# Cross attention on one core: the two key tiles of a slot weighed apart, each behind one score unit

## The chip, the cores and the metric

The kernel runs on one core of a Trainium2 chip. The metric is the device time of one execution in microseconds (us). The five engines of a core run side by side and meet at semaphores: TensorE (PE; its weight loads are shown apart, as PEld), VectorE (DVE), ScalarE (ACT), GpSimd (POOL), and the queue that issues the DMAs (SP).

## What is computed

Eight sequences of 56 tokens with 128 channels go through two layers. Layer 0 is a self attention, a cross attention over 1500 context vectors of 64 channels per sequence (16 heads), two MLPs and a mixture of eight experts; layer 1 is another cross attention over the same context, a self attention and another mixture. The part that matters here is the core of the two cross attentions:

```python
a = softmax(einsum('bhsd,bhtd->bhst', q, k) * D ** (-0.5), axis=-1)   # t: 1500 keys, s: 56 tokens
o = einsum('bhst,bhtd->bhsd', a, v)
```

The key and value projections are folded into the queries and the output, so that for each sequence the kernel multiplies a matrix of 896 columns (16 heads x 56 tokens) with the 1500 x 64 context directly, once for the scores and once to weigh it.

## The kernel before

`cross(call)` of the PE program (call 0 is the cross attention of layer 0, call 1 that of layer 1) handles eight batches. A batch has 12 key tiles of 125 keys, in `KPAIRS = 6` pairs. One pass of the loop `for n in range(KPAIRS * BATCH)` is called a slot here: 48 slots per call, six per batch, numbered 0 to 5 within a batch. In slot n PE does four things:

- **Scores** (line 1798, `score_term`). Two units, `first = 2n+2` and `second = 2n+3`, one for each half of the 896 columns, of the next pair of key tiles. A unit is 3 terms in call 0 (high x low parts of queries and keys: Ql, then Kl, then Kh) and 4 in call 1 (one more that subtracts the row maxima). Each term is two matmuls, for t = 0 and 1. They use the array as two tiles of 64 rows (partitions 0-63 and 64-127) and write two PSUM banks (0 and 1, or 2 and 3), so the two run together. They are in fp32r.
- **Maxima** (line 1768, `max_scores`). Chunks of scores of a later batch, 128 queries x 500 keys (or twice 250), from which DVE takes row maxima (line 1229). `maximum_half(k, t)` issues half t of chunk k; a half uses 64 rows of the array, as a score matmul does, and is put beside one of the other half. Slot n holds chunks 2n and 2n+1. A batch has 11 chunks, numbered m = 0 to 10; `half_slots` starts them three places ahead (`LEAD`), so that chunk m of the next batch stands at place k = m - 3 of this one, and place 8 is empty. The banks come from `MAX_BANKS` in call 0 (4, 5 and 7 in turn) and are 4 and 5 in call 1.
- **Weighing** (line 1818, `weigh(k)`). Key tile k = 2n and 2n+1: the exponentials P of the pair (125 keys x 448 columns, twice) are multiplied by the values of that tile (XX in call 0, craw in call 1). These are plain fp32 matmuls over 125 rows and 64 columns, the two column halves of the array side by side; each instruction runs as two passes, which the trace lists as two LDWEIGHTS and two MATMULs. The sum over the 12 tiles of a batch stands in bank 6. `weigh` waits for both exponentials of the pair (`p_ready`) and, at the head of a batch, for the previous batch's sum to have been moved (`o_moved`).
- **Others**. In call 0 the slots 2 and 4 of a batch begin with transposes of the keys of batch b+2 into bank 7 (line 1709, `key_transposes`); ACT copies them out twice, to Kh and Y (lines 874 and 875, `keys`), and counts `y_ready`. Slot 4 has the transpose of the row maxima (line 1778, `row_maxima`). In call 1 every second slot has `denominators` (line 1830), matmuls on tiles of 32 columns.

ACT takes the exponentials (line 896), one for each unit, when `sc_ps` says that its last term is written; its loop puts `keys(b + 2, 0)` behind the exponential of unit 7 of a batch and `keys(b + 2, 1)` behind that of unit 11. In call 1 POOL adds the exponentials up for the denominators (lines 676 and 680). DVE does, besides the maxima, one division for each batch (line 1254).

The order is written out by hand in each engine's program; nothing reorders it. Before the change a slot reads (a term is a pair of score matmuls):

```
M(2n, 0)  first term 0  M(2n, 1)  first terms 1..  second terms 0..last-1
M(2n+1, 0)  second last term  M(2n+1, 1)  [denominators]  weigh(2n)  weigh(2n+1)
```

A maxima chunk may overwrite its bank only when DVE has read what was there (`max_read`). In bank 7 of call 0 it must also wait until ACT has copied the transposed keys out (`y_ready`), and the first matmul that meets a fresh copy is the first of slot 3 and the first of slot 5:

```python
if max_bank(call, b, m, t) == 7 and (b >= 2 or m >= LEAD):
    at, i = divmod((UNITS * (b - 1) + m - LEAD) // 2, KPAIRS)
    pe.wait_ge(y_ready, min(2 * at + (4 if i < 2 else 5 if i < 4 else 6), 2 * BATCH))
```

Of the kernel before, what the change touches and what calls it, by code (L numbers as in the profile page):

```python
# [5 lines left out]
BATCH, SEQ, C = 8, 56, 128  # L6
# [20 lines left out]
CHUNKS = HQ_TILES + (HQ_TILES + 1) // 2  # L27
UNITS = 2 * KPAIRS
QUARTER = HALF // 2
LEAD = 3  # L30
# [4 lines left out]
def half_slots(k):  # L35

    b, m = divmod(k + LEAD, UNITS)
    return b + 1, m
# [54 lines left out]
def build_program(nc, d, out):  # L93
# [3 lines left out]
    with ExitStack() as ctx:  # L97
# [3 lines left out]
        def sem(name):  # L101
            return ctx.enter_context(nc.semaphore(name))
# [232 lines left out]
        max_read = [sem("max_read_0"), sem("max_read_1")]  # L335
# [22 lines left out]
        def q_half(tile, t, b, h2):  # L358
            return tile[64 * t:64 * t + 64, b, 8 * h2:8 * h2 + 8, :].rearrange("p h q -> p (h q)")
# [1140 lines left out]
        def _(pe):  # L1500
# [199 lines left out]
            def key_transposes(b, c):  # L1700

                pe.wait_ge(xx_ready, b + 1)
                if b or c:
                    pe.wait_ge(y_ready, 2 * b + c)
                if b >= 2:
                    b_, m_ = half_slots(UNITS * (b - 2) + (2, 7)[c])
                    pe.wait_ge(max_read[1], CHUNKS * b_ + m_ + 1)
                for j in range((4, 2)[c]):
                    ins = pe.transpose(PS[:, 7, j * KP:(j + 1) * KP],
                                       XX[:, b % 3, 2 * (4 * c + j):2 * (4 * c + j) + 2, :].rearrange("p t c -> p (t c)"),  # L1710
                                       ident[0:KP, 0:KP])
                ins.then_inc(kt_ps, 1)

            def cross(call):
                TERMS = 3 + call
# [56 lines left out]
                def row_maxima(b):  # L1772
                    g = b + BATCH * call
                    pe.wait_ge(negm_ready, g + 1)
                    if b == 0:
                        for t in range(2):
                            pe.wait_ge(max_read[t], CHUNKS * (g + 1))
                    pe.transpose(PS[0:HQ_TILES, 4, 0:128], negm[:, :], ident[:, :]).then_inc(negT_ps, 1)

                def score_term(u, n, order=(0, 1)):  # L1780

                    b, i, h2 = u // UNITS, u % UNITS // 2, u % 2
                    g = b + BATCH * call
                    if n == 0 and u % UNITS == 0:
                        pe.wait_ge(kl_ready, g + 1)
                        pe.wait_ge(ql0_ready, 2 + call)
                        if b == 0:
                            pe.wait_ge(q_copied, HEADS * (call + 1))
                        else:
                            pe.wait_ge(ql_ready, HEADS * (call + 1))  # L1790
                    if n == 0 and u + UNITS * BATCH * call >= 2:
                        pe.wait_ge(p_ready, u + UNITS * BATCH * call - 1)
                    if u % UNITS == 0 and n == (1, 3)[call]:
                        pe.wait_ge(mrow_loaded, 32 * (g + 1))
                    for t in order:
                        lhs = ((Kh, b % 3), (Kl, b % 2), (Kh, b % 3), None)[n]
                        q = (Ql, Qh, Qh, mrow)[n]
                        ins = pe.matmul(PS[0:KP, 2 * h2 + t, 0:HALF],  # L1798
                                        lhs[0][64 * t:64 * t + 64, lhs[1], i * KP:(i + 1) * KP] if lhs
                                        else one_rows[64 * t:64 * t + 64, :],  # L1800
                                        q_half(q, t, b if lhs else b % 2, h2), start=n == 0, stop=n == TERMS - 1)
                    if n == TERMS - 1:
                        ins.then_inc(sc_ps, 1)
# [5 lines left out]
                def weigh(k):  # L1809
                    b, i, t = k // UNITS, k % UNITS // 2, k % 2  # L1810
                    g = b + BATCH * call
                    if t == 0:
                        pe.wait_ge(p_ready, UNITS * g + 2 * i + 2)
                        if i == 0 and g:
                            pe.wait_ge(o_moved, g)
                    values = XX[:, b % 3, 2 * i + t, :] if call == 0 else craw[:, b * KT + 2 * i + t, :]
                    for h2 in range(2):
                        ins = pe.matmul(PS[64 * h2:64 * h2 + 64, 6, 0:HALF], values, P[:, i % 2, h2, t, :],  # L1818
                                        start=i == 0 and t == 0, stop=i == KPAIRS - 1 and t == 1)
                    if t == 1:  # L1820
                        ins.then_inc(pv_ps, 1)

                def denominators(n):
                    b, i = divmod(n, KPAIRS // 2)
                    pe.wait_ge(pair_added, 3 * n + 3)
                    if i == 0 and b:
                        pe.wait_ge(d_moved, b)
                    for j in range(4):
                        h2, o = j // 2, j % 2 * QUARTER
                        ins = pe.matmul(PS[32 * j:32 * j + 32, 7, 0:QUARTER], ones64[:, 0:32],  # L1830
                                        sums[:, n % 2, h2, o:o + QUARTER], start=i == 0, stop=i == KPAIRS // 2 - 1)
                    ins.then_inc(den_ps, 1)
# [24 lines left out]
                def maximum_half(k, t):  # L1857
                    nb, m = half_slots(k)
                    if nb < BATCH and m < CHUNKS:
                        max_scores(nb, m, t)  # L1860

                for n in range(KPAIRS * BATCH):
                    b, i = divmod(n, KPAIRS)
                    if call == 0 and i in (2, 4) and b + 2 < BATCH:
                        key_transposes(b + 2, (2, 4).index(i))
                    first, second = 2 * n + 2, 2 * n + 3
                    last = n == KPAIRS * BATCH - 1
                    if i == 4 and b + 1 < BATCH:
                        row_maxima(b + 1)
                    maximum_half(2 * n, 0)  # L1870
                    if not last:
                        score_term(first, 0, (1, 0))
                    maximum_half(2 * n, 1)
                    if not last:
                        for j in range(1, TERMS):
                            score_term(first, j)
                        for j in range(TERMS - 1):
                            score_term(second, j)
                    maximum_half(2 * n + 1, 0)
                    if not last:  # L1880
                        score_term(second, TERMS - 1, (1, 0))
                    maximum_half(2 * n + 1, 1)
                    if call == 1 and n >= 3 and n % 2:
                        denominators(n // 2 - 1)
                    weigh(2 * n)
                    weigh(2 * n + 1)
                if call == 1:
                    denominators(KPAIRS * BATCH // 2 - 1)
# [133 lines left out]
            pe.wait_ge(wB_loaded, 8 * 16)  # L2022
            queries(0, wq2, 3 * 16)
            cross(0)
            outputs(0)
            project(lambda c, t: tok(big1[:, c, :], t), lambda c: w_a2[0][:, c * C:(c + 1) * C], 4)
# [10 lines left out]
            pe.wait_ge(moe_read, 1)  # L2037
            queries(1, w_qL1, 7 * 16)
            cross(1)
            outputs(1)  # L2040
            project(lambda c, t: tok(big1[:, c, :], t), lambda c: w_oL1[:, c, :], 8)
# [55 lines left out]
```

## Time and profile before

| | us |
|---|---|
| median of 3 runs | 772.53 |
| lowest and highest of them | 767.98, 774.43 |
| the profiled execution, its own time | 776.85 |
| its span (first to last instruction) | 774.9 |
| loop of call 0 (48 slots) | from about 125 to 298 |
| loop of call 1 (48 slots) | from about 446 to 643 |

The profiled execution is one run of the same program: its span is what the instructions fill, and 1.95 us lie around it. Start times in the rows are us from the start of the span. PE busy is counted from the modelled ends of matmuls, which overlap: two matmuls that run together, or one that starts while the last drains, are not added. So for PE the start times tell more than the busy share.

### The profile page before, as it was taken

Reading aid. Unit: us, or ns where it says so; the run is one execution under the profiler, and the core shown is the slowest. Engines: PE = TensorE matmul, PEld = TensorE weight load, DVE = VectorE, ACT = ScalarE, POOL = GpSimd, SP = SyncE. Lnnn points to the kernel's source line nnn. Section 1 sums busy time; section 2 is a strip of 40 time slices with the busy share of each in tenths; the row PEclk is TensorE's granted clock in tenths of the full one; section 3 lists DMA queues with packets and bytes.
Section 4 is the critical chain, followed back from the end, with each engine's and each line's share of the span. In section 5 each row is a group of like instructions: output and inputs, shape, how many; then the busy total and the mean of one; then the engine's idle time right before and its main releaser. Section 6 shows DMA issues by size and latency. Waiting matters only on the chain.

```text
span 774.9 us, 11851 instructions
## 1 busy us (share of the span) xinstructions
PE 686.1 (89%) x4444; PEld 430.7 (56%) x4444; DVE 486.4 (63%) x1124; ACT 367.0 (47%) x574; POOL 322.5 (42%) x224
## 2 busy tenths in 40 slices
PE   0868689999999997889998999999999996888894
PEld 0455345555555553558995555555555552545794
DVE  7888976566666612578863856665766511556775
ACT  1632384555555553136644845454545452222681
POOL 4132470222112000203752888877887783001372
PEclk9999777999999999989999999999999998897798
DMA  9500200000000012104231000111010001000520
GB/s 247 119 2 2 65 1 1 1 13 14 14 13 13 2 26 82 56 14 164 96 68 41 21 21 1 33 34 34 1 33 14 14 14 54 1 1 14 162 84 12
DMA packets 24938, 31.03 MB, mean 40 GB/s; under 512 B 9122, under 2 KB 15770, under 8 KB 24882
## 3 DMA queue, kind: packets, MB, share of 16 engines
q1 hardware_dynamic: 24882, 30.29, 13.8%
q8 instruction: 35, 0.57, 0.3%
q14 instruction: 21, 0.17, 0.1%
HBM read 29.80 MB, written 0.31 MB: 39 GB/s over the span
## 4 chain that ended last, share of the span: by engine, by line
PE 73%; DVE 20%; ACT 3%; issue 2%; POOL 1%; DMA 1%; SPq 0%; DVEq 0%; ACTq 0%
PE PS L1818 19%; PE PS L1798 17%; PE PS L1768 8%; PE PS L1947 7%; PE PS L1960 5%; DVE mx L1229 3%; PE PS L1531 2%; PE PS L1539 2%; PE PS L1553 2%; DVE outs L1254 2%; PE PS L1609 1%; DVE hat L1073 1%; PE PS L1830 1%; PE PS L1521 1%; PE PS L1913 1%
## 5 line engine op out<-in xcount | busy, mean ns | idle before, releaser
L1229 DVE TENSOR_REDUCE mx<-PS 128x1 f32<-128x500 f32 (+2 forms) x352 | 210.7, 647 | 104.9 <-PE PS L1768 104.7
L896 ACT ACTIVATE P<-PS 125x896 f32<-125x896 f32 x192 | 170.6, 917 | 171.0 <-PE PS L1798 159.1
L1768 PE MATMUL PS<-Kh,Qh 64*128 64x500 f32 (+1 forms) x448 | 124.3, 376 | 5.0 <-DVE mx L1229 2.4
L680 POOL TENSOR_TENSOR sums<-sums,P 125x896 f32<-125x896 f32 x48 | 101.6, 2117 | 35.6 <-ACT P L896 33.7
L1768 PEld LDWEIGHTS PS<-Kh,Qh 64*128 64x128 f32 x448 | 70.4, 193 | 66.4 <-issue 33.4
L1798 PE MATMUL PS<-Ql,Kh 64*125 64x448 f32 x384 | 98.9, 403 | 0.0
L710 POOL TENSOR_TENSOR wl<-we,wh 128x1024 fp32r<-128x1024 f32 (+1 forms) x16 | 30.2, 1894 | 141.4 <-DVE wh L1324 141.4
L1798 PE MATMUL PS<-Qh,Kh 64*125 64x448 f32 x384 | 82.8, 369 | 0.0
L1818 PE MATMUL PS<-P,craw 125*64 125x448 f32 x384 | 82.8, 552 | 0.0
L659 POOL TENSOR_TENSOR Kl<-Y,Kh 128x750 fp32r<-128x750 f32 x16 | 29.1, 1826 | 128.7 <-ACT Y L875 112.8
L1818 PE MATMUL PS<-P,XX 125*64 125x448 f32 x384 | 82.6, 552 | 0.0
L1798 PE MATMUL PS<-Qh,Kl 64*125 64x448 f32 x384 | 79.1, 372 | 0.4 <-DMA Qh<-negT 0.4
L1947 PE MATMUL PS<-xhl,wh 128*128 128x448 f32 x192 | 61.4, 388 | 2.2 <-ACT sg L996 1.4
L1798 PEld LDWEIGHTS PS<-Ql,Kh 64*125 64x125 f32 x384 | 47.8, 185 | 12.8 <-ACT P L896 5.2
L676 POOL TENSOR_TENSOR sums<-P 125x896 f32<-125x896 f32 x24 | 51.5, 2145 | 3.7 <-ACT P L896 3.7
L1798 PEld LDWEIGHTS PS<-Qh,Kh 64*125 64x125 f32 x384 | 46.5, 187 | 2.2
L1798 PEld LDWEIGHTS PS<-Qh,Kl 64*125 64x125 f32 x384 | 44.8, 187 | 2.8 <-DMA Qh<-negT 1.1
L1798 PE MATMUL PS<-mrow,one_rows 64*125 64x448 f32 x192 | 44.0, 366 | 0.0
L1818 PEld LDWEIGHTS PS<-P,craw 125*64 125x64 f32 x384 | 23.3, 136 | 37.1 <-issue 28.2
L1818 PEld LDWEIGHTS PS<-P,XX 125*64 125x64 f32 x384 | 23.4, 136 | 36.1 <-issue 34.2
L1947 PEld LDWEIGHTS PS<-xhl,wh 128*128 128x128 f32 x192 | 38.4, 200 | 7.1 <-ACT sg L996 1.9
L1337 DVE TENSOR_TENSOR al<-PS,ah 128x448 fp32r<-128x448 f32 x64 | 38.2, 617 | 2.0 <-ACT ah L989 0.4
(241 smaller groups left out, 1081.7 us busy)
## 6 DMA issues: line engine op xcount, KB each, us to landing
we<-in_W SPq DMA_DIRECT2D x16, 256.0 KB, 2.9
rden<-inverses SPq DMA_DIRECT2D x28, 112.0 KB, 2.8
Y<-in_ctxT SPq DMA_DIRECT2D x8, 375.0 KB, 3.0
we<-in_gp SPq DMA_DIRECT2D x8, 256.0 KB, 2.7
we<-in_up SPq DMA_DIRECT2D x8, 256.0 KB, 3.0
we<-in_dp SPq DMA_DIRECT2D x8, 256.0 KB, 3.7
craw<-in_ctx SPq DMA_DIRECT2D x1, 2016.0 KB
big<-gates SPq DMA_DIRECT2D x4, 448.0 KB, 4.0
```

Source lines behind the costliest of these rows:

```text
L659: pool.tensor_tensor(Kl[:, b % 2, :], Y[:, b % 2, :], Kh[:, b % 3, :], ALU.subtract).then_inc(kl_ready, 1)
L676: pool.tensor_tensor(sums[:, m % 2], P[:, 0, :, 0, :], P[:, 0, :, 1, :], ALU.add).then_inc(pair_added, 1)
L680: pool.tensor_tensor(sums[:, m % 2], sums[:, m % 2], P[:, 1, :, t, :], ALU.add).then_inc(pair_added, 1)
L710: pool.tensor_tensor(wl[:, e % 2, 0:first], we[:, e % 2, 0:first], wh[:, e % 2, 0:first].bitcast(f32), ALU.subtract).then_inc(up_split, 1)
L896: sc.activation(P[:, n % 2, h2, :, :], PS[0:KP, 2 * h2:2 * h2 + 2, 0:HALF], ACT.Exp, scale=scale) \
L1229: v.tensor_reduce(dst, src, AX.X, ALU.max).then_inc(max_read[t], 1)
L1337: v.tensor_tensor(al[:, e % 2, c, :], PS[:, up_bank(call, c), 0:TOK], ah[:, e % 2, c, :].bitcast(f32), ALU.subtract).then_inc(lo_done, 1)
L1768: ins = pe.matmul(PS[:, max_bank(call, b, m, t), k * n:(k + 1) * n], q[:, r * 128:(r + 1) * 128], Kh[64 * t:64 * t + 64, b % 3, o:o + n], ...
L1798: ins = pe.matmul(PS[0:KP, 2 * h2 + t, 0:HALF], lhs[0][64 * t:64 * t + 64, lhs[1], i * KP:(i + 1) * KP] if lhs else one_rows[64 * t:64 * t ...
L1818: ins = pe.matmul(PS[64 * h2:64 * h2 + 64, 6, 0:HALF], values, P[:, i % 2, h2, t, :], start=i == 0 and t == 0, stop=i == KPAIRS - 1 and t ...
L1947: mm = pe.matmul(PS[:, bank, 0:TOK], w[:, e % 2, j, c * 128:(c + 1) * 128], x, start=i == 0, stop=i == 2)
L1960: mm = pe.matmul(PS[:, 4 + e % 2, 0:TOK], w[:, e % 2, c * 128:(c + 1) * 128], x[:, e % 2, c, :], start=i == 0 and c == 0, stop=i == 2 and ...
```

## The change

Only the PE program changes, in the loop of `cross`, for both calls. The four steps of a slot come in another order: `weigh(2n)` moves to the middle of the slot, behind the last term of the first unit. The second maxima chunk and the second unit follow it, interleaved as in the first half (maxima beside term 0, not beside the last term). `weigh(2n+1)` stays at the end. In slot 0 of each call a wait is added, for the three leading chunks of batch 1 to have been read. No instruction other than that wait is added or taken away.

```diff
                     if not last:
                         for j in range(1, TERMS):
                             score_term(first, j)
-                        for j in range(TERMS - 1):
-                            score_term(second, j)
+                    if n == 0:
+                        for t in range(2):
+                            pe.wait_ge(max_read[t], CHUNKS * (1 + BATCH * call) + LEAD)
+                    weigh(2 * n)
                     maximum_half(2 * n + 1, 0)
                     if not last:
-                        score_term(second, TERMS - 1, (1, 0))
+                        score_term(second, 0, (1, 0))
                     maximum_half(2 * n + 1, 1)
+                    if not last:
+                        for j in range(1, TERMS):
+                            score_term(second, j)
                     if call == 1 and n >= 3 and n % 2:
                         denominators(n // 2 - 1)
-                    weigh(2 * n)
                     weigh(2 * n + 1)
```

One slot of call 0 on PE, before (L1768 maxima, L1798 scores, L1818 weighing; x4 are the four matmuls of two key tiles):

```order
L1768 MATMUL PS<-Kh,Qh 128x500
L1798 MATMUL PS<-Ql,Kh 125x448 x2
L1768 MATMUL PS<-Kh,Qh 128x500
L1798 MATMUL PS<-Qh,Kl 125x448 x2
L1798 MATMUL PS<-Qh,Kh 125x448 x2
L1798 MATMUL PS<-Ql,Kh 125x448 x2
L1798 MATMUL PS<-Qh,Kl 125x448 x2
L1768 MATMUL PS<-Kh,Qh 128x500
L1798 MATMUL PS<-Qh,Kh 125x448 x2
L1768 MATMUL PS<-Kh,Qh 128x500
L1818 MATMUL PS<-P,XX 64x448 x4
```

The same slot on PE, after:

```order
L1768 MATMUL PS<-Kh,Qh 128x500
L1798 MATMUL PS<-Ql,Kh 125x448 x2
L1768 MATMUL PS<-Kh,Qh 128x500
L1798 MATMUL PS<-Qh,Kl 125x448 x2
L1798 MATMUL PS<-Qh,Kh 125x448 x2
L1818 MATMUL PS<-P,XX 64x448 x2
L1768 MATMUL PS<-Kh,Qh 128x500
L1798 MATMUL PS<-Ql,Kh 125x448 x2
L1768 MATMUL PS<-Kh,Qh 128x500
L1798 MATMUL PS<-Qh,Kl 125x448 x2
L1798 MATMUL PS<-Qh,Kh 125x448 x2
L1818 MATMUL PS<-P,XX 64x448 x2
```

The row of weighing of four matmuls has become two rows of two, with score and maxima matmuls on either side of each.

The end of slot 2 and the first matmul of slot 3 of a batch in call 0, on PE, before (the chunks of this stretch are two matmuls of 250 columns; in brackets the semaphores that a row waits for):

```order
L1798 MATMUL PS<-Qh,Kl 125x448 x2
L1768 MATMUL PS<-Kh,Qh 128x250 [waits max_read_0]
L1768 MATMUL PS<-Kh,Qh 128x250
L1798 MATMUL PS<-Qh,Kh 125x448 x2
L1768 MATMUL PS<-Kh,Qh 128x250 [waits max_read_1]
L1768 MATMUL PS<-Kh,Qh 128x250
L1818 MATMUL PS<-P,XX 64x448 [waits p_ready]
L1818 MATMUL PS<-P,XX 64x448 x3
L1768 MATMUL PS<-Kh,Qh 128x250 [waits y_ready,max_read_1]
```

And after, from the weighing in the middle of slot 2:

```order
L1818 MATMUL PS<-P,XX 64x448 [waits p_ready]
L1818 MATMUL PS<-P,XX 64x448
L1768 MATMUL PS<-Kh,Qh 128x250 [waits max_read_0]
L1768 MATMUL PS<-Kh,Qh 128x250
L1798 MATMUL PS<-Ql,Kh 125x448 [waits p_ready]
L1798 MATMUL PS<-Ql,Kh 125x448
L1768 MATMUL PS<-Kh,Qh 128x250 [waits max_read_1]
L1768 MATMUL PS<-Kh,Qh 128x250
L1798 MATMUL PS<-Qh,Kl 125x448 x2
L1798 MATMUL PS<-Qh,Kh 125x448 x2
L1818 MATMUL PS<-P,XX 64x448 x2
L1768 MATMUL PS<-Kh,Qh 128x250 [waits y_ready,max_read_1]
```

Between the last term of the second unit (Qh,Kh) and the matmul that waits for `y_ready` there stood four weighing matmuls; now there are two. The wait for `p_ready` of the weighing stands in the middle of the slot.

In call 1, the second half of a slot with denominators (L1830), on PE, before:

```order
L1798 MATMUL PS<-Ql,Kh 125x448 x2
L1798 MATMUL PS<-Qh,Kl 125x448 x2
L1798 MATMUL PS<-Qh,Kh 125x448 x2
L1768 MATMUL PS<-Kh,Qh 128x500
L1798 MATMUL PS<-mrow,one_rows 125x448 x2
L1768 MATMUL PS<-Kh,Qh 128x500
L1830 MATMUL PS<-sums,ones64 32x224 x4
L1818 MATMUL PS<-P,craw 64x448 x4
```

And after:

```order
L1818 MATMUL PS<-P,craw 64x448 x2
L1768 MATMUL PS<-Kh,Qh 128x500
L1798 MATMUL PS<-Ql,Kh 125x448 x2
L1768 MATMUL PS<-Kh,Qh 128x500
L1798 MATMUL PS<-Qh,Kl 125x448 x2
L1798 MATMUL PS<-Qh,Kh 125x448 x2
L1798 MATMUL PS<-mrow,one_rows 125x448 x2
L1830 MATMUL PS<-sums,ones64 32x224 x4
L1818 MATMUL PS<-P,craw 64x448 x2
```

The denominators still stand right ahead of a weighing. The orders of DVE, ACT, POOL and SP are the same as before.

## Rows read from the trace of the kernel before

**Rows 1.** The page: span, and busy time of TensorE (busy us, share, instructions).

```profile
span 774.9 us, 11851 instructions
...
PE 686.1 (89%) x4444; PEld 430.7 (56%) x4444; DVE 486.4 (63%) x1124; ACT 367.0 (47%) x574; POOL 322.5 (42%) x224
```

**Rows 2.** The page: the chain that ended last, shares of the span by engine.

```profile
PE 73%; DVE 20%; ACT 3%; issue 2%; POOL 1%; DMA 1%; SPq 0%; DVEq 0%; ACTq 0%
```

**Rows 3.** Windows: length; busy of PE, PEld, DVE, ACT, POOL; PEclk, DMA share, GB/s.

```profile
147.00:170.00 23.00, 22.97 (x161) 13.09 (x159) 15.13 (x26) 12.80 (x18) 4.77 (x4) 1.00 0.04 12
...
274.00:297.00 23.00, 23.00 (x151) 11.24 (x149) 1.64 (x4) 12.63 (x16) 0.00 (x0) 1.00 0.05 12
...
465.00:491.00 26.00, 26.00 (x209) 15.63 (x207) 14.91 (x28) 13.13 (x16) 21.61 (x12) 1.00 0.09 25
```

**Rows 4.** Waits of PEld, from 130, 446 and 277.8 us on: total us, times, longest.

```profile
PEld PS L1768 <- DVE mx L1229: 12.0, 22, 0.7
...
PEld PS L1768 <- DVE mx L1229: 7.0, 10, 1.1
...
PEld PS L1798 <- ACT P L896: 3.5, 5, 0.7
```

**Rows 5.** Timeline, a slot of call 0 without maxima: start us, us, engine, line, instruction.

```profile
277.81 0.47 PE L1798 MATMUL PS<-Ql,Kh 64*125 64x448 f32 x2
278.12 0.37 PE L1798 MATMUL PS<-Qh,Kl 64*125 64x448 f32 x2
278.32 0.36 PE L1798 MATMUL PS<-Qh,Kh 64*125 64x448 f32 x2
...
278.93 0.36 PE L1798 MATMUL PS<-Qh,Kh 64*125 64x448 f32 x2
...
279.22 1.72 PE L1818 MATMUL PS<-P,XX 125*64 125x448 f32 x8
...
280.88 0.18 PEld L1798 LDWEIGHTS PS<-Ql,Kh 64*125 64x125 f32 x2 [0.70 <-ACT P L896]
```

**Rows 6.** Timeline, the last weighing of call 0: four key tiles' weighing in a row.

```profile
294.60 3.23 PE L1818 MATMUL PS<-P,XX 125*64 125x448 f32 x16
```

**Rows 7.** Timeline, end of slot 2 and start of slot 3, call 0, ACT and PE.

```profile
155.45 1.77 ACT L896 ACTIVATE P<-PS 125x896 f32<-125x896 f32 x2 [2.37 <-PE PS L1798]
...
157.58 0.60 ACT L875 ACTIVATE Y<-PS 128x500 f32<-128x500 f32 x1
...
156.56 1.72 PE L1818 MATMUL PS<-P,XX 125*64 125x448 f32 x8
158.32 0.35 PE L1768 MATMUL PS<-Kh,Qh 64*128 64x250 f32 x1
```

**Rows 8.** Timeline, end of slot 4 and start of slot 5, call 0, ACT and PE.

```profile
163.14 1.74 ACT L896 ACTIVATE P<-PS 125x896 f32<-125x896 f32 x2 [1.94 <-PE PS L1798]
...
165.03 0.39 ACT L875 ACTIVATE Y<-PS 128x250 f32<-128x250 f32 x1
...
163.85 1.72 PE L1818 MATMUL PS<-P,XX 125*64 125x448 f32 x8
165.56 0.47 PE L1768 MATMUL PS<-Kh,Qh 64*128 64x500 f32 x1
```

**Rows 9.** Timeline, call 1, DVE's division and the next batch's first slot on PE.

```profile
490.76 2.53 DVE L1254 TENSOR_TENSOR outs<-ostage,rden 128x448 f32<-128x448 f32 x1
...
491.86 1.72 PE L1818 MATMUL PS<-P,craw 125*64 125x448 f32 x8
493.94 0.49 PE L1768 MATMUL PS<-Kh,Qh 64*128 64x500 f32 x1 [0.36 <-DVE mx L1229]
```

**Rows 10.** Timeline and chain, call 1: the last scores, and the last exponential.

```profile
638.63 0.37 PE L1798 MATMUL PS<-mrow,one_rows 64*125 64x448 f32 x2
...
639.04 0.92 ACT P L896
```

**Rows 11.** Windows, the head of call 0's loop: same columns as rows 3.

```profile
121.00:124.00 3.00, 3.00 (x19) 2.72 (x17) 1.03 (x3) 1.83 (x2) 0.00 (x0) 0.50 0.00 0
```

## The prediction

> **What bounds the kernel now.** I read the page first: TensorE is busy for 89% of the span, more than any other engine [rows 1], and it carries 73% of the chain that ended last [rows 2]. An average hides stages, so next come the windows over the two loops that change. In call 0 with maxima, in call 0's last batch without maxima, and in call 1, PE is busy for 22.97 of 23, 23.00 of 23 and 26.00 of 26 us, while DVE has 15, 2 and 15 us of work, ACT 13 and POOL at most 22 [rows 3]. So in both loops PE alone sets the pace, and nothing that helps another engine can shorten a slot. Only waits inside PE's own stream can be won.
>
> The list of waits seems to show some: weight loads of the maxima wait 12.0 us in call 0 and 7.0 us in call 1, by their label for DVE to have read a bank [rows 4]. This is what spreading the chunks would cure, so the label has to be tested. The last batch of call 0 has no maxima. There the score matmul behind the weighing shows an idle weight loader of 0.70 us as well, five times 0.7, now labelled with the exponentials [rows 4, 5]. The same 0.7 with whatever name stood last: it is the shape of the stream at that point, not a release. What that shape costs is the heart of the forecast.
>
> **Price of a block of weighing.** Take the slot of rows 5. Pairs of score matmuls start 278.32 - 278.12 = 0.20 apart in mid stream (0.205 over the three steps from 278.32 to 278.93). The first pair behind a weighing takes 278.12 - 277.81 = 0.31, 0.105 more. The last pair ahead of one takes 279.22 - 278.93 = 0.29, 0.085 more. The block itself lasts from 279.22 to 280.88, 1.66 us. How long would it be with no edges? At the end of call 0 two blocks stand together: 16 matmuls in 3.23 us against 8 in 1.72 [rows 5, 6], so four further steps (8 matmuls, two at a time) cost 1.51, 0.377 each. Hence 1.66 - 1.51 = 0.15 of the block is edge. One block among row-tiled scores costs 0.105 + 0.085 + 0.15 = 0.34 us beyond its matmuls. That doubled block is also the proof that it is the edges: no such loss lies inside.
>
> By the Trainium skill (TensorEngine Tiling (Array Packing), Key Properties) a change of the tiling mode, as against a change of tile within one mode, drains TensorE. The scores use two tiles of 64 rows and the weighing two of 64 columns, so by this rule the loss belongs to each entry and exit, and the rule speaks against the change: the spacing of chunks is bought with two more drains a slot. With the fixed 166 ns of a lone warm matmul (TensorE: Matmul & The Clock Gate, Single matmul latency) for each, an estimate from that page would be 2 x 0.166 x 94 = 31 us.
>
> **The change, part by part.**
>
> *Split block.* Each slot but the last of each call gets one more block of weighing among scores: 2 x 47 = 94. Work is unchanged, edges double: 94 x 0.34 = +32.0 us. Nothing covers it, since PE is the bound. The lower bound is 0 (if entering and leaving were free and the loss belonged to the slot); the upper one is the whole idle of the loader, 0.70 for each, 66 us. I take 0.34, because it is a difference of starts on the bounding engine.
>
> *Keys' copies in bank 7.* This is a wait that the new order uncovers. The first matmul of slots 3 and 5 in call 0 needs ACT's copies, which stand behind the second unit's exponential in ACT's order. Let T be the start of that unit's last matmuls. Its exponential starts 639.04 - 638.63 = 0.41 after T and takes 0.92 [rows 10]. In slot 2 the two exponentials end at 155.45 + 1.77 = 157.22, and the waiting matmul starts at 158.32, 1.10 later, with Y's copy ending 0.14 ahead of it [rows 7]. After the change the matmul can start at T + 0.41 + 0.92 + 1.10 = T + 2.43 at the earliest. PE gets there at T + 0.29 + (1.66 - 2 x 0.377) = T + 1.20. It stands for 1.23 us. Before it stood 158.32 - (156.56 + 1.66) = 0.10, so +1.13. In slot 4 the copies are of 250 columns: exponentials end at 164.88, the matmul starts at 165.56, 0.68 later [rows 8]; so T + 2.01 against T + 1.20, 0.81, and before 165.56 - (163.85 + 1.66) = 0.05: +0.76. Behind the standing matmul is all of PE. Six batches have these transposes: 6 x 1.89 = +11.3 us. Bounds: 0 if the copies were sooner than I place them; 15 if in addition the two exponentials still ran into each other.
>
> *Weighing in mid slot needs P sooner.* `p_ready` of the second unit comes at T + 0.41 + 0.92 = T + 1.33. The middle weighing is reached at T + 1.20 and three score steps, 0.31 + 0.20 + 0.29 = 0.80 more, so T + 2.00, without maxima, and later with them. That leaves 0.67 us: no wait. At a batch's head ACT also moves the last sum in between, which uses up most of that once a batch. I take 0; if it is missed by 0.1 everywhere it is 9 us.
>
> *Maxima's spacing.* In call 1 the division of 2.53 us sits in DVE's order ahead of a chunk's reductions, and PE is held: its block ends 491.86 + 1.66 = 493.52, the next matmul starts 493.94 [rows 9], 0.42, for about six batches. With chunks half a slot apart DVE starts that division no sooner, but PE arrives 0.34 later: I take 0.25 each back, -1.5 us. The bound of all such gains is those 6 x 0.42 = 2.5 and the small waits above.
>
> *Tails and the added wait.* At each call's end the last exponentials are what is waited for. In the last slot with scores the weighing that used to lie behind them (0.75 us and edges) now lies ahead: in call 1, whose end hangs on POOL behind the exponential, +0.75 more than counted; call 0 +0.15. The wait added in slot 0 is for reductions that DVE finishes about when P is ready: 0 to 1 us, taken as 0. The denominators stay beside a weighing and bring no further edge.
>
> **Sum.** 32.0 + 11.3 - 1.5 + 0.9 = +42.7 us. On the profiled execution's own time: 776.85 + 42.7 = 819.5. The median shown is 772.53, 4.3 lower, so against such runs I expect 815, 5.5% more.
>
> **Rivals.**
>
> 1. *Edges only.* The keys' wait isn't there or is as small as before. 772.5 + 32.0 - 1.5 + 0.9 = 804. For it: bank 7 is one of three and most slots don't touch it. Against: the order shows that matmul right behind the shortened weighing, and before the change it already stood for 0.10 and 0.05.
> 2. *The labels are right, and it is faster.* The 19.0 us that the loader waits for DVE's maxima [rows 4] are real; chunks half a slot apart end them. The place is the first maxima matmul of each slot, and it decides if DVE is later there than PE's block ends. With free edges: 772.5 - 19 = 754. Against: the 0.70 without maxima, and DVE with 15 of 23 us of work.
> 3. *Edges follow the work, not the number of blocks*, so that the change does nothing to the time: 773. Against: rows 6.
> 4. *P late.* ACT is later than I place it and the middle weighing waits, say 0.15 in each of 94 slots: 815 + 14 = 829.
> 5. *The clock falls.* In all three loop stretches the granted clock is 1.00, that is 2.4 GHz [rows 3]. At the head of call 0's loop, where PE came from a stretch of waits, it is 0.50, 1.2 GHz [rows 11]. The new gaps are about 1 us, twice a batch. If one batch of 23 us ran at 1.2 GHz, it would cost some 20 us more: 835 and above.
>
> **Chances.** Forecast 0.68, rival 1 0.14, rival 2 0.03, rival 3 0.02, rival 4 0.09, rival 5 0.04. Less than 1% apart is about what a measurement of this kernel can't tell from no change. Faster by over 1%: 0.03; within 1%: 0.02; slower by over 1%: 0.95. The range holds the forecast with 10 us either way for the terms' own errors, rival 1 from 799 on and the better part of rival 4: 799 to 829. It leaves out rivals 2, 3 and 5.
>
> **What would show each step.** A plain slot of call 0's last batch takes 3.07 us before (280.88 - 277.81) and should take 3.41; a block of weighing should be 0.91 us from its start to the next score, two in each slot, with an idle loader ahead of each. The loops' starts of slots 3 and 5 in call 0 should show the maxima matmul some 1.2 and 0.8 us late, behind Y's copy; a batch of call 0 should grow by 6 x 0.34 + 1.9 = 3.9 us and one of call 1 by about 2. The waits for DVE's maxima should not fall in a way that the slots feel. I am wrong if the slot without maxima stays at 3.07, wrong in the second step if these two matmuls start on time, and wrong on the fourth rival if the middle weighing waits for the exponentials.

## The result, and the profile after

| | before | after |
|---|---|---|
| median, us | 773.48 (767.98 to 777.92, 4 runs) | 811.07 (808.73 to 812.99, 4 runs) |
| ratio | | 1.0488 (95% interval 1.0414 to 1.0562) |
| span of the profiled execution | 774.9 | 811.0 |

The changed kernel is 37.6 us slower, 4.9%. The forecast was 42.5 us above the 772.53 then shown. The page after (span; busy time; shares of the chain that ended last):

```profile
span 811.0 us, 11853 instructions
...
PE 714.8 (88%) x4444; PEld 410.9 (51%) x4444; DVE 476.7 (59%) x1124; ACT 372.5 (46%) x574; POOL 321.7 (40%) x224
...
PE 75%; DVE 14%; ACT 5%; issue 4%; POOL 1%; DMA 1%; SPq 0%; DVEq 0%; ACTq 0%
```

Against [rows 1, 2] the same 4444 matmul records stand in a longer span, and TensorE still carries the chain. The weight loader even did less in all. None of these lines says where 36 us went; the spacing of the starts does. PE's timeline of three half slots without maxima:

```profile
298.97 0.97 PE L1818 MATMUL PS<-P,XX 125*64 125x448 f32 x4
299.87 0.47 PE L1798 MATMUL PS<-Ql,Kh 64*125 64x448 f32 x2
300.18 0.36 PE L1798 MATMUL PS<-Qh,Kl 64*125 64x448 f32 x2
300.38 0.37 PE L1798 MATMUL PS<-Qh,Kh 64*125 64x448 f32 x2
300.68 0.97 PE L1818 MATMUL PS<-P,XX 125*64 125x448 f32 x4
...
302.38 0.97 PE L1818 MATMUL PS<-P,XX 125*64 125x448 f32 x4
```

Two half slots take 302.38 - 298.97 = 3.41 us, where a slot of the same work took 3.07 [rows 5]. Each block of two steps shows the same edges as the block of four did: 0.31 behind it (299.87 to 300.18), 0.30 ahead of it (300.38 to 300.68), and 0.90 for itself (298.97 to 299.87) where two steps inside a block are 0.75. No wait is listed here for PE. So it is 0.34 per added block, as priced. In slots with maxima the starts of the weighing blocks mostly give 0.35 per slot (in call 1, 4.45 to 4.80 and 3.94 to 4.30 us).

The second term (the keys' copies) shows in the list of PE's waits within call 0's loop, and in the timelines of ACT and PE at the end of a slot 2 and of a slot 4:

```profile
PE PS L1768 <- ACT Y L875: 11.4, 12, 1.2
```

```profile
162.84 0.92 ACT L896 ACTIVATE P<-PS 125x896 f32<-125x896 f32 x1 [1.03 <-PE PS L1798]
163.65 0.58 ACT L874 ACTIVATE Kh<-PS 128x500 fp32r<-128x500 f32 x1
164.12 0.59 ACT L875 ACTIVATE Y<-PS 128x500 f32<-128x500 f32 x1
...
162.43 0.36 PE L1798 MATMUL PS<-Qh,Kh 64*125 64x448 f32 x2
162.72 0.97 PE L1818 MATMUL PS<-P,XX 125*64 125x448 f32 x4
164.86 0.35 PE L1768 MATMUL PS<-Kh,Qh 64*128 64x250 f32 x1 [1.16 <-ACT Y L875]
...
145.60 0.97 PE L1818 MATMUL PS<-P,XX 125*64 125x448 f32 x4
147.32 0.46 PE L1768 MATMUL PS<-Kh,Qh 64*128 64x500 f32 x1 [0.75 <-ACT Y L875]
```

Read it from T = 162.43, the last score pair. The exponential starts 0.41 later, the copy Y ends at 164.71, and PE's maxima matmul starts at 164.86 = T + 2.43, in place of 162.72 + 0.90 = 163.62. It stands 1.24 us; in slot 5 it is 147.32 - 146.50 = 0.82. The forecast had T + 2.43, 1.23 and 0.81 from [rows 7, 8, 10]. Two such waits in each of six batches are the twelve that the list has.

Third, something was won in call 1. DVE, POOL and PE around the division, after (the POOL row is the addition that was running):

```profile
525.17 1.09 DVE L1254 TENSOR_TENSOR outs<-ostage,rden 128x448 f32<-128x448 f32 x1
526.18 1.25 DVE L1229 TENSOR_REDUCE mx<-PS 128x1 f32<-128x500 f32 x2
...
523.66 2.11 POOL L680 TENSOR_TENSOR sums<-sums,P 125x896 f32<-125x896 f32 x1 [2.57 <-ACT P L896]
...
527.35 0.97 PE L1818 MATMUL PS<-P,craw 125*64 125x448 f32 x4
528.25 0.49 PE L1768 MATMUL PS<-Kh,Qh 64*128 64x500 f32 x1
```

And POOL's row before, at the division of [rows 9]:

```profile
490.68 2.13 POOL L680 TENSOR_TENSOR sums<-sums,P 125x896 f32<-125x896 f32 x1
```

Before, the division began at 490.76, 0.08 behind the start of a POOL addition, and took 2.53 us, until 493.29. That is 0.48 behind the addition's end at 492.81. Now it begins 1.51 into an addition that ends at 525.77 and takes 1.09, until 526.26, again 0.49 behind. PE's next maxima matmul starts straight behind its block (527.35 + 0.90 = 528.25), with no wait. Before, the wait was longer than the 0.42 us in front of that matmul, since the chunk's second half was held too:

```profile
494.52 0.49 PE L1768 MATMUL PS<-Kh,Qh 64*128 64x500 f32 x1
```

It starts 0.58 behind the first half (493.94), where it is 0.31 without a wait. From block to block this slot takes 4.75 us in before and 3.94 in f2 (below), which has no such wait: 0.8 us, in each of five batches (one of them 0.66).

### The profile page after: what moved, and what is told of

It is laid out like the page before. It is cut to its first block, busy times and chain, and to the rows that moved or that the text cites. A ratio compares the mean times of both kernels' runs of the same rounds, so it can differ in the third digit from the quotient of the medians.

```text
span 811.0 us, 11853 instructions
## 1 busy us (share of the span) xinstructions
PE 714.8 (88%) x4444; PEld 410.9 (51%) x4444; DVE 476.7 (59%) x1124; ACT 372.5 (46%) x574; POOL 321.7 (40%) x224
## 4 chain that ended last, share of the span: by engine, by line
PE 75%; DVE 14%; ACT 5%; issue 4%; POOL 1%; DMA 1%; SPq 0%; DVEq 0%; ACTq 0%
PE PS L1818 20%; PE PS L1798 16%; PE PS L1768 11%; PE PS L1951 6%; PE PS L1964 5%; PE PS L1539 3%; PE PS L1531 3%; DVE mx L1229 2%; PE PS L1830 1%; PE PS L1609 1%; PE PS L1513 1%; PE PS L1729 1%; ACT Y L875 1%; PE PS L1521 1%; PE PS L1709 1%
## 5 line engine op out<-in xcount | busy, mean ns | idle before, releaser
L1768 PE MATMUL PS<-Kh,Qh 64*128 64x500 f32 (+1 forms) x448 | 126.5, 395 | 14.5 <-ACT Y L875 11.4
L1768 PEld LDWEIGHTS PS<-Kh,Qh 64*128 64x128 f32 x448 | 64.0, 195 | 128.4 <-issue 77.4
L680 POOL TENSOR_TENSOR sums<-sums,P 125x896 f32<-125x896 f32 x48 | 102.4, 2134 | 50.0 <-ACT P L896 48.1
L1798 PE MATMUL PS<-Ql,Kh 64*125 64x448 f32 x384 | 121.8, 431 | 0.0
L1818 PE MATMUL PS<-P,XX 125*64 125x448 f32 x384 | 93.9, 569 | 0.1
L1818 PE MATMUL PS<-P,craw 125*64 125x448 f32 x384 | 93.3, 564 | 0.1
L1798 PE MATMUL PS<-Qh,Kl 64*125 64x448 f32 x384 | 73.9, 371 | 0.4 <-DMA Qh<-negT 0.4
L1798 PE MATMUL PS<-Qh,Kh 64*125 64x448 f32 x384 | 73.8, 369 | 0.0
L1798 PEld LDWEIGHTS PS<-Ql,Kh 64*125 64x125 f32 x384 | 54.6, 186 | 21.1 <-issue 17.5
L1798 PEld LDWEIGHTS PS<-Qh,Kl 64*125 64x125 f32 x384 | 44.6, 187 | 2.7 <-DMA Qh<-negT 1.1
L1798 PEld LDWEIGHTS PS<-Qh,Kh 64*125 64x125 f32 x384 | 38.6, 187 | 2.5
L1951 PE MATMUL PS<-xhl,wl 128*128 128x448 f32 x96 | 36.7, 382 | 0.0
L989 ACT ACTIVATE ah<-PS 128x448 fp32r<-128x448 f32 x64 | 33.1, 548 | 7.2 <-DVE PS L1331 6.4
L1798 PE MATMUL PS<-mrow,one_rows 64*125 64x448 f32 x192 | 36.1, 368 | 0.0
```

The source lines that it names most:

```text
L680: pool.tensor_tensor(sums[:, m % 2], sums[:, m % 2], P[:, 1, :, t, :], ALU.add).then_inc(pair_added, 1)
L989: sc.activation(ah[:, e % 2, c, :], PS[:, up_bank(call, c), 0:TOK], ACT.Identity).then_inc(hi_done, 1)
L1768: ins = pe.matmul(PS[:, max_bank(call, b, m, t), k * n:(k + 1) * n], q[:, r * 128:(r + 1) * 128], Kh[64 * t:64 * t + 64, b % 3, o:o + n], ...
L1798: ins = pe.matmul(PS[0:KP, 2 * h2 + t, 0:HALF], lhs[0][64 * t:64 * t + 64, lhs[1], i * KP:(i + 1) * KP] if lhs else one_rows[64 * t:64 * t ...
L1951: mm = pe.matmul(PS[:, bank, 0:TOK], w[:, e % 2, j, c * 128:(c + 1) * 128], x, start=i == 0, stop=i == 2)
```

## The experiments

Beside ratios I use the length of the two loops in each profile: from the start of the first score matmul (L1798) of a call (118.8 and 440.7 us in before, a few us ahead of the rounded times given further up) to the start of the last matmul behind its loop (at the L1892 and L1896 of before). What lies outside them is unchanged and moves by some us between executions. Where I compare single slots, I take the start of a weighing block and the start of the last block of the slot before.

| kernel | call 0 | call 1 | sum | against before | ratio (95%) |
|---|---|---|---|---|---|
| before | 179.6 | 205.4 | 385.0 | | |
| after | 204.8 | 219.3 | 424.1 | +39.1 | 1.049 (1.041 to 1.056) |
| e1 spacing alone | 188.4 | 221.7 | 410.1 | +25.1 | 1.035 (1.029 to 1.040) |
| e2 split alone | 203.8 | 222.4 | 426.2 | +41.2 | 1.056 (1.049 to 1.062) |
| e3 after, keys first | 191.4 | 219.2 | 410.6 | +25.6 | 1.034 (1.028 to 1.040) |
| e4 spacing, keys first | 185.8 | 222.0 | 407.8 | +22.8 | 1.031 (1.026 to 1.037) |
| d1 tiny, tiling and format | 197.9 | 223.5 | 421.4 | +36.4 | one run |
| d2 tiny, format | 187.8 | 214.4 | 402.1 | +17.1 | one run |
| d3 tiny, tiling | 194.1 | 221.0 | 415.0 | +30.0 | one run |
| d4 tiny, neither | 182.4 | 210.9 | 393.3 | +8.3 | one run |
| f3 maxima at term 1 | 184.0 | 215.0 | 399.0 | +14.0 | 1.021 (1.013 to 1.028) |
| f2 division later | 179.7 | 201.8 | 381.4 | -3.6 | 0.996 (0.993 to 1.000) |
| f1 keys first, division later | 177.3 | 201.7 | 379.0 | -6.0 | 0.992 (0.988 to 0.995) |

**What makes an edge.** Four kernels add one tiny matmul between the two units of each slot of before, and nothing else but a wait for a P that is ready by then:

```diff
                         for j in range(1, TERMS):
                             score_term(first, j)
+                        pe.wait_ge(p_ready, second + UNITS * BATCH * call - 1)
+                        pe.matmul(PS[0:64, 2, 504:512], ident[0:KP, 0:64], ident[0:KP, 0:8], start=True, stop=True)          # d1
+                        pe.matmul(PS[0:KP, 2, 504:512], ident[0:64, 0:KP], ident[0:64, 0:8], start=True, stop=True)          # d2
+                        pe.matmul(PS[0:64, 2, 504:512], Kh[0:KP, b % 3, 0:64], Qh[0:KP, b, 0, 0:8], start=True, stop=True)   # d3
+                        pe.matmul(PS[0:KP, 2, 504:512], Kh[0:64, b % 3, 0:KP], Qh[0:64, b, 0, 0:8], start=True, stop=True)   # d4
```

> The kernel before, with one tiny matmul of 8 columns between the two units of each slot but the last: fp32, 125 rows by 64 columns, as the weighing is, result unused. 94 entries and exits and next to no work; order and waits otherwise as before. Theory: an edge is paid for each block, whatever is in it: about 0.34 us plus some 0.05 for the matmul itself; a slot without maxima takes 3.4 to 3.5 us instead of 3.07. Rival (edges follow the work): 3.1.

> The same tiny matmul in fp32, but on 64 rows by 125 columns, the scores' own tiling: the number format changes, the tiling doesn't. If the tiling makes the edge: 3.1 to 3.2 us for a slot without maxima. If the format makes it: 3.4 to 3.5.

> The same tiny matmul in fp32r, the scores' own format, on 125 rows by 64 columns: the tiling changes, the format doesn't. If the tiling makes the edge: 3.35 to 3.5 us for a slot without maxima. If the format makes it: 3.1 to 3.2.

> The control: the same tiny matmul in fp32r on 64 rows by 125 columns, neither format nor tiling changed. Both theories: what a tiny matmul costs by itself in this stream, 0.02 to 0.15 us a slot: 3.1 to 3.2.

PE's timeline of a slot without maxima, d3:

```profile
296.30 0.47 PE L1798 MATMUL PS<-Ql,Kh 64*125 64x448 f32 x2
296.61 0.37 PE L1798 MATMUL PS<-Qh,Kl 64*125 64x448 f32 x2
296.81 0.37 PE L1798 MATMUL PS<-Qh,Kh 64*125 64x448 f32 x2
297.11 0.22 PE L1878 MATMUL PS<-Qh,Kh 125*64 125x8 f32 x1
297.26 0.47 PE L1798 MATMUL PS<-Ql,Kh 64*125 64x448 f32 x2
297.56 0.37 PE L1798 MATMUL PS<-Qh,Kl 64*125 64x448 f32 x2
297.77 0.36 PE L1798 MATMUL PS<-Qh,Kh 64*125 64x448 f32 x2
298.06 1.72 PE L1818 MATMUL PS<-P,XX 125*64 125x448 f32 x8
```

And d4:

```profile
298.40 0.47 PE L1798 MATMUL PS<-Ql,Kh 64*125 64x448 f32 x2
...
299.12 0.16 PE L1878 MATMUL PS<-Qh,Kh 64*125 64x8 f32 x1
...
299.52 0.48 PE L1798 MATMUL PS<-Qh,Kh 64*125 64x448 f32 x2
299.93 2.10 PE L1818 MATMUL PS<-P,XX 125*64 125x448 f32 x10
```

From the first score pair to the weighing the slot of before takes 279.22 - 277.81 = 1.41 us [rows 5]. d3 takes 298.06 - 296.30 = 1.76, d4 299.93 - 298.40 = 1.53; the like stretches of d1 and d2 take 1.83 and 1.63. Eight columns in the weighing's tiling and the scores' format cost 0.35 us: 0.30 ahead of them, 0.15 for themselves and 0.30 behind, where the score pairs alone would be 0.20 apart. The same eight columns in the scores' own tiling cost 0.12. So tiling makes 0.20 to 0.23 beyond the same matmul in the scores' tiling, and an fp32 operand (which runs as two passes) adds 0.07 to 0.10 in either tiling. The whole slots take 3.49, 3.29, 3.41 and 3.19 us. Three of the four expectations hold; d2's 3.29 lies between its two alternatives of 3.1 to 3.2 and 3.4 to 3.5: the format has a price too, which I had put at nothing. Per slot over both loops, d1 to d4 cost 0.39, 0.18, 0.32 and 0.09 (36.4, 17.1, 30.0 and 8.3 over 94): the same order. Each of the four is a single run, but the slots of a run agree within 0.02 us. So an edge is paid for an excursion with next to no work in it, and the largest part of it, 0.20 to 0.23 us, is the tiling's. How the 0.34 of a full block divides between tiling and format no run shows; the two prices found here add up to 0.27 to 0.33. The Trainium skill (TensorEngine Tiling (Array Packing), Key Properties) says that changing the tiling mode drains TensorE; these four kernels agree as far as a price goes, with 0.20 to 0.23 us for the change of tiling there and back.

**The split without the new spacing.**

```diff
                         for j in range(1, TERMS):
                             score_term(first, j)
+                    if n == 0:
+                        for t in range(2):
+                            pe.wait_ge(max_read[t], CHUNKS * (1 + BATCH * call) + LEAD)
+                    weigh(2 * n)
+                    if not last:
                         for j in range(TERMS - 1):
                             score_term(second, j)
...
-                    weigh(2 * n)
                     weigh(2 * n + 1)
```

> The order before, but with weigh(2n) moved behind the first unit; the second maxima chunk stays beside the last term of the second unit: the split without the spacing. Theory of edges: 94 more blocks at 0.34 us, 32 us, and the keys' wait of 1.2 and 0.8 us in slots 3 and 5 of call 0, 11 us: 811 to 816, ratio 1.05 to 1.055; a slot without maxima takes 3.41 us. Rival, that the new place of the maxima is what costs: ratio near 1.00 here.

816.76 us median, ratio 1.056, just above the 811 to 816 expected, with the after kernel at 1.049; a slot without maxima takes 3.42 us. The split alone is the whole loss. In call 0 nearly all slots are as in the changed kernel within 0.05 us. In call 1 the two differ by 3.1 us in favour of the change as made. Some 2.2 of it lie in the slots with denominators, which take 4.91 and 4.81 us here and 4.80 and 4.70 in after, and 0.6 behind the loop's last scores; the other slots agree once batch 0 is past. Why the slots with denominators gain stays open.

**The spacing without the split, and one place later.** e1 puts the second chunk beside term 0 of the second unit, f3 beside term 1; both weigh both tiles at the end:

```diff
-                        for j in range(TERMS - 1):
-                            score_term(second, j)
+                        score_term(second, 0)          # f3 only
                     maximum_half(2 * n + 1, 0)
                     if not last:
-                        score_term(second, TERMS - 1, (1, 0))
+                        score_term(second, 0, (1, 0))  # e1; f3: term 1
                     maximum_half(2 * n + 1, 1)
+                    if not last:
+                        for j in range(1, TERMS):      # f3: from 2
+                            score_term(second, j)
```

> The order before, but with the second maxima chunk beside term 0 of the second unit instead of its last term, and both key tiles weighed together at the slot's end: the spacing without the split. Theory of edges: the number of blocks is as before, so a slot without maxima stays at 3.07 us and the whole stays within 1% of before; call 1 may win the wait behind DVE's division (0.7 us a batch, 4 in all), call 0 loses about 0.4 us a batch in slot 3, since the second exponential starts a little later: ratio 0.99 to 1.00. Rival, that the waits labelled with DVE's maxima are real: 19 us faster, ratio 0.975.

> Like the run with spacing alone, but the second maxima chunk stands beside term 1 of the second unit, one pair of score matmuls later: 1.15 us behind the first chunk in call 0, 1.45 in call 1. Theory (in that run PE waited for DVE to read the bank 1.26 us after the first chunk's start): no wait is left in call 1, and at most a small one in call 0; loops within 5 us of before, ratio 1.00 to 1.01. Rival (any second chunk away from the slot's end costs, by the order of row tiles): still 1.02 or more.

Both expectations were missed: 800.94 and 786.91 us, ratios 1.035 and 1.021. DVE's and PE's timelines of a slot of call 1 in e1:

```profile
486.99 2.52 DVE L1229 TENSOR_REDUCE mx<-PS 128x1 f32<-128x500 f32 x4 [2.01 <-PE PS L1768]
...
486.47 0.49 PE L1768 MATMUL PS<-Kh,Qh 64*128 64x500 f32 x1
...
487.41 0.37 PE L1798 MATMUL PS<-mrow,one_rows 64*125 64x448 f32 x2
487.73 0.49 PE L1768 MATMUL PS<-Kh,Qh 64*128 64x500 f32 x1
487.73 0.69 PE L1798 MATMUL PS<-Ql,Kh 64*125 64x448 f32 x2
488.31 0.49 PE L1768 MATMUL PS<-Kh,Qh 64*128 64x500 f32 x1
```

DVE runs four reductions without a gap, 0.63 each. The first ends at 487.62, the second at 488.25; the halves of the second chunk, which need those two banks, start at 487.73 and 488.31, right behind each, and the steps up to them are 0.32 and 0.58, where two pairs in mid stream are 0.20 apart. So with two banks there are two deadlines after a chunk's start: 1.26 us for the next chunk's first half, 1.84 for its second (488.31 - 486.47). Moving the second chunk forward without any weighing ahead of it had brought it nearer to the first, not half a slot away. In f3 the first half keeps its deadline (1.35 behind), but the second half starts 473.12 - 471.28 = 1.84 us behind the first chunk, on the second deadline:

```profile
471.28 0.49 PE L1768 MATMUL PS<-Kh,Qh 64*128 64x500 f32 x1
...
472.63 0.40 PE L1768 MATMUL PS<-Kh,Qh 64*128 64x500 f32 x1
...
473.12 0.49 PE L1768 MATMUL PS<-Kh,Qh 64*128 64x500 f32 x1
```

I had reckoned with the first deadline only. In call 1 a slot with two chunks (slot 2) takes 4.54 us in e1 and 4.34 in f3 against 3.94 in before, and slot 4, which has one chunk alone, takes 3.91 in all three: the deadlines are the loss there. (A slot without maxima stays at 3.07 in e1, as expected.)

In the order before, the second chunk stands behind one or two more pairs and meets both deadlines, except behind the division in call 1 and, which I overlooked, in slot 2 of call 0. This is the only slot of call 0 whose two chunks use the same two banks (4 and 5 twice in `MAX_BANKS`). PE and DVE in before:

```profile
154.29 0.38 PE L1768 MATMUL PS<-Kh,Qh 64*128 64x250 f32 x1
...
155.66 0.28 PE L1768 MATMUL PS<-Kh,Qh 64*128 64x250 f32 x1
...
156.14 0.49 PE L1768 MATMUL PS<-Kh,Qh 64*128 64x250 f32 x2
156.56 1.72 PE L1818 MATMUL PS<-P,XX 125*64 125x448 f32 x8
...
154.82 1.27 DVE L1229 TENSOR_REDUCE mx<-PS 128x2 f32<-128x500 f32 x2 [1.60 <-PE PS L1768]
```

DVE has read the second bank at 154.82 + 1.27 = 156.09. The second half starts at 156.14, right behind, and 1.85 after the first chunk's start: the second deadline. PE's list of waits in this loop is empty all the same. And e2, after its weighing in mid slot:

```profile
160.42 0.38 PE L1768 MATMUL PS<-Kh,Qh 64*128 64x250 f32 x1
...
163.19 0.27 PE L1768 MATMUL PS<-Kh,Qh 64*128 64x250 f32 x1
163.40 0.97 PE L1818 MATMUL PS<-P,XX 125*64 125x448 f32 x4
```

Here the second chunk stands beside the same last term, but late enough, and no deadline is felt. Block to block, slot 2 of call 0 takes:

| | before | d1 to d4 | f3 | e1 | e2 | after |
|---|---|---|---|---|---|---|
| us | 4.51 | 4.50 to 4.53 | 4.71 | 4.92 | 4.47 | 4.47 |

The tiny matmuls, which cost up to 0.42 us in a slot without maxima, cost nothing here: the slot ends a fixed time behind the deadline. f3 and e1 have one and two more pairs behind it, 0.20 each. The split should have added 0.34 and takes 0.04 off, so it gives back about 0.39 us. That slot also explains 1.4 of the 4.4 us that f3 lost in call 0 (seven times 0.20), and slot 3, with the wait for the keys' copy, 2.3 more (3.90 for 3.51 us, six times); 0.7 stays open.

**The copies of the keys.** e3 is the changed kernel, e4 is e1, each with ACT's copies ahead of the exponential:

```diff
+                    if b + 2 < BATCH and call == 0 and at in (5, 9):
+                        keys(b + 2, (5, 9).index(at))
                     if k + 2 < UNITS * BATCH:
                         exp(k + 2)
                     if b + 2 < BATCH:
-                        if call == 0 and at in (5, 9):
-                            keys(b + 2, (5, 9).index(at))
```

> The changed kernel, with ACT's copies of the transposed keys (L874, L875) ahead of the second unit's exponential instead of behind it, all else the same. If the two waits in slots 3 and 5 cost what the profile shows, 1.23 and 0.82 us in each of six batches, this takes 12 us off the changed kernel: about 799, ratio 1.034 against before, and the two matmuls start right behind the weighing. Rival, that they only hide another wait (for DVE or for P): less than 4 us off.

> Spacing without the split (as in the first of these runs) and ACT's copies of the keys ahead of the second exponential. Theory of edges: nothing is added, the small waits of before (0.10 and 0.05 us in slots 3 and 5, 0.7 us a batch in call 1) go: 765 to 769, ratio 0.99. Rival (labels real): 750.

e3 came out at 799.70 us, 11.4 below the changed kernel; its call 0 is 13.4 shorter and call 1 the same, and the maxima matmul of slot 3 starts straight behind its block in PE's timeline:

```profile
158.50 0.97 PE L1818 MATMUL PS<-P,XX 125*64 125x448 f32 x4
159.40 0.38 PE L1768 MATMUL PS<-Kh,Qh 64*128 64x250 f32 x1
```

The second term is thus shown, and nothing else was waiting in those places. The 13.4 is more than the term, since it also takes in what these waits cost in before: f1 below, whose call 0 differs from before only in the copies and the division, gains 2.3 there. e4's expectation fell with e1's: the deadlines of DVE are still missed in call 1 (222.0 us), while call 0 gets 2.6 us back.

**The order before, with the two waits taken out.** f2 moves DVE's division in call 1 behind the chunk of place 11, f1 does it in both calls and puts the keys' copies first:

```diff
-                    if b and at == 10:
+                    if b and at == 10 + call:    # f2; f1: 11
                         divide(b - 1)
```

> The kernel before, with DVE's division in call 1 alone moved behind the chunk of place 11. Theory (a DVE operation on two SBUF operands that starts within a POOL tensor operation ends 0.5 us after it): the division starts about 1.3 us later within the same POOL addition, takes 1.1 us or so instead of 2.5, and PE no longer waits in slot 0: 4 us off, ratio 0.995. Rival: the division takes 2.5 us wherever it stands in call 1, and the wait moves by one chunk: 1.00.

> The kernel before with its own order on TensorE; ACT's copies of the keys stand ahead of the second unit's exponential, and DVE's division (L1254) stands behind the maxima chunk of place 11 instead of that of place 10, in both calls. Theory: the small waits in slots 3 and 5 of call 0 (0.10 and 0.05 us, and the disorder behind them, 0.2) and the wait behind the division in call 1 (0.7 us a batch) go: 6 us, ratio 0.992. Rival: the division then holds up the next batch's chunk instead: 1.00.

f2: DVE's and POOL's rows at the division:

```profile
489.80 0.87 DVE L1254 TENSOR_TENSOR outs<-ostage,rden 128x448 f32<-128x448 f32 x1
...
488.06 2.13 POOL L680 TENSOR_TENSOR sums<-sums,P 125x896 f32<-125x896 f32 x1
```

It ends at 490.67, 0.48 behind the addition's end at 490.19, and call 1 is 3.6 us shorter, close to the 4 expected. The ratio of 0.996 agrees, though its interval reaches 1. f1 is at 764.95 us, ratio 0.992 (0.988 to 0.995), as expected: 0.8% faster than the kernel before, with TensorE's order untouched.

## Why the prediction came out as it did

The time came out inside the range, and the two large terms were right in size and in mechanism. The term of the spacing was not, and its error is most of the 5 us between forecast and result.

- **What bounds the kernel.** Held: PE alone. Of the waits labelled with DVE, most are the stream's own shape, as forecast, but not all: "the same 0.7, not a release" was concluded from slots without maxima for all the others. Slot 2 of call 0 and the slot behind the division in call 1 held real waits for DVE, some 2.7 and 3.8 us of the 19.0. In after, the loader's idle put down to DVE's maxima rose from 28.3 to 48.1 us over the span, though PE's own list has no wait for DVE's maxima in either loop: the label alone decides neither way.
- **Split block, +32.0.** Held: 3.41 for 3.07 us, and by the starts of the blocks about 0.345 for each of 94, 32.4. That the cost belongs to the excursion and not to the amount of weighing is shown by d1 and d3. The forecast ascribed all of it to entering and leaving the tiling; d2 shows a share of the number format. That the other estimate, 31 us, is close in size too is therefore in part luck.
- **Keys' copies, +11.3.** Held: slots 3 and 5 grew by 1.49 and 1.10 us (3.51 to 5.00 and 3.78 to 4.88), 1.90 beyond the two splits, so 11.4 over six batches.
- **P in mid slot, 0.** Held: PE's lists of waits in the loops have no wait for P, and the slots at a batch's head grew by no more than the others.
- **Maxima's spacing, -1.5.** Mis-sized: it measured about -6.5. One part is the wait behind the division, -3.8: five slots went from 4.71 us on average to 4.29 in spite of the 0.345. The step had the division start no sooner and last as before, and took 0.42 us as the whole wait, of which 2.5 us was to be the bound. The division's 2.53 us were mostly a wait for POOL, a later start shortened it to 1.09, and the wait was 0.8 with both halves of the chunk; f2 takes it away alone and gains 3.6. The other part is slot 2 of call 0, -2.7 (seven times 0.39), a deadline that the forecast did not have. Both gains are in e2 as well, so they come from the time that the middle weighing puts between chunks or ahead of the division, and not from the chunks' place within their unit.
- **Tails, +0.9.** Held, by distances: in call 1 the loop's end stands 7.48 us behind the last score pair (7.49 before), and in call 0 3.75 (4.16), though 0.75 us of weighing now lies ahead of that pair: +1.1. No run tests it by itself.
- **The sum.** 32.4 + 11.4 - 6.5 + 1.1 = 38.4, beside the 39.1 by which the loops grew. A batch of call 0 grew by 3.5 us where 3.9 was forecast, and one of call 1 by 1.3 where it was about 2; the two missing terms are the difference.
- **Rivals.** Edges only: excluded by e3. The labels are right, and it is faster: excluded as a whole, but its mechanism holds in the two places above, where it was worth 6.5 of the 19 us. Edges follow the work: excluded by d1 and d3. P late: no. The clock: apart from the first microseconds of each loop, which start at 0.50 as in before [rows 11], the windows in both loops stay at 1.00.

The windows of after, one in each loop's body (columns as in rows 3):

```profile
299.00:320.00 21.00, 21.00 (x126) 8.27 (x124) 0.91 (x3) 11.94 (x14) 0.00 (x0) 1.00 0.05 13
507.00:534.00 27.00, 27.00 (x199) 13.28 (x197) 14.68 (x27) 12.34 (x16) 20.57 (x11) 1.00 0.08 25
```

PE reads as fully busy as in [rows 3], while a slot without maxima takes 3.41 us instead of 3.07: busy time does not show an edge, starts do.

## What to carry to other kernels

On TensorE group the matmuls of one tiling: each stretch of another tiling and format among them cost about 0.34 us here (0.35 for eight columns, 0.12 of it without the change of tiling), so splitting one to even out another engine's load has to win more than that. Before moving a block, list what stood behind it in cover: here ACT's copy, two banks' reads by DVE, and one exponential each had a deadline counted from a PE instruction, and for ACT's copy the arithmetic from one traced slot gave the new waits to 0.02 us. An idle time whose releaser changes name from stage to stage with the same length is the stream's own shape there. Test it in each kind of slot, though: beside the release itself (a matmul that starts 0.05 us behind the end of the read it needs is waiting, even where the list of waits is empty), and by whether the slot grows when work is added to it.

## What the runs showed of the hardware that I had not expected

A DVE operation on two SBUF operands that begins while a POOL tensor operation runs ended 0.48 to 0.52 us behind that operation's end, in before (2.53 us long), after (1.09) and f2 (0.87). Where no POOL operation overlaps, the same division takes 0.60 to 0.62 (call 0's last batches in the same traces). DVE's reductions from PSUM kept their 0.63 us beside running additions (two in 1.26 us from 523.99 in after, beside the addition that starts at 523.66). The Trainium skill (SBUF — State Buffer, SBUF: two separate sides) states that the port pair of DVE and GpSimd is an exclusive lock held for the whole instruction, and that the loser blocks; the three traces agree, with 2.53 against 0.60 us for one operation. It is why a start 1.4 us deeper into the addition made the division 1.4 us shorter.
